# Second half of the one-hot test moved to ScalarE, sampled values stored channel-first, expert weights loaded and split elsewhere

**Trace summary.** The page is one execution under the profiler, slowest core; times in us unless marked ns, Lnnn a source line. Parts: engine busy times, 40 slices in busy tenths (PEclk is TensorE's granted clock), DMA queues, the critical chain, the costliest instruction groups (busy, mean ns, idle before and its releaser), DMA issues.

```text
span 1072.6 us, 14393 instructions
## 1 busy us (share of the span) xinstructions
PE 681.3 (64%) x4061; PEld 420.9 (39%) x4061; DVE 666.6 (62%) x1746; ACT 305.5 (28%) x695; POOL 428.8 (40%) x379
## 2 busy tenths in 40 slices
PE   4639679569567620488889647575774111599992
PEld 2214334224223310367774223233342111487882
DVE  1738899999997966444446524455462777543444
ACT  1012232222222312144444214242432001144440
POOL 2302222327217167700005596876510470366551
PEclk9969799789798855699996578797885555599997
DMA  7476454536365314133332100000002500011114
GB/s 203 172 227 197 148 199 148 185 128 221 102 220 178 109 35 117 56 97 110 111 85 59 28 17 25 23 22 20 11 1 68 187 0 0 23 40 43 43 36 131
DMA packets 83594, 102.55 MB, mean 96 GB/s; under 512 B 11288, under 2 KB 66014, under 8 KB 83295
## 3 DMA queue, kind: packets, MB, share of 16 engines
q1 hardware_dynamic: 61566, 80.76, 23.7%
q0 software_dynamic: 6592, 13.51, 4.5%
q10 hardware_dynamic: 15360, 7.34, 2.4%
HBM read 81.92 MB, written 19.66 MB: 95 GB/s over the span
## 4 chain that ended last, share of the span: by engine, by line
DVE 35%; PE 34%; POOL 12%; issue 10%; DMA 5%; ACT 2%; SPq 1%; DVEq 0%; POOLq 0%; ACTq 0%
DVE oh L1074 4%; DMA oh<-index 4%; PE PS L1826 3%; DVE ctok L1064 3%; PE PS L1804 3%; POOL yb L581 3%; PE PS L1809 3%; POOL xs L549 2%; PE PS L1634 2%; DVE oh L1073 2%; POOL qhi L604 2%; DVE pk L1087 2%; PE PS L1817 2%; DVE pkr L1037 2%; PE PS L1594 2%
## 5 line engine op out<-in xcount | busy, mean ns | idle before, releaser
L581 POOL DMA_INDIRECT yb<-ys,yrow x64 | 63.3, 989 | 144.8 <-DMA ys<-y 120.0
L549 POOL DMA_INDIRECT xs<-xn,row x64 | 74.8, 1169 | 47.9 <-DVE row L1034 29.8
L1529 PE MATMUL PS<-ident,gs 128*128 128x128 f32 x320 | 57.7, 308 | 54.9 <-ACT vv L723 54.9
L715 ACT COPY gs<-PS 128x512 f32<-128x512 f32 x80 | 46.9, 586 | 113.7 <-PE PS L1520 103.7
L1515 PE MATMUL PS<-oh,T 128*128 128x512 bf16 x240 | 74.8, 425 | 4.9 <-DVE oh L1073 4.9
L1520 PE MATMUL PS<-oh,T 128*32 128x512 bf16 x960 | 75.8, 425 | 0.3 <-issue 0.3
L544 POOL TENSOR_TENSOR vv<-vv,coef 128x1280 f32<-128x1280 f32 x16 | 38.7, 2417 | 92.4 <-DVE coef L1057 92.0
L1529 PEld LDWEIGHTS PS<-ident,gs 128*128 128x128 f32 x320 | 37.6, 154 | 94.7 <-issue 90.9
L1204 DVE TENSOR_REDUCE nmx<-PS 128x4 f32<-128x616 f32 x64 | 48.8, 794 | 40.3 <-PE PS L1675 40.0
L723 ACT COPY vv<-PS 128x256 f32<-128x256 f32 x80 | 30.0, 375 | 140.1 <-DVE pk L1087 133.4
L1074 DVE TENSOR_SCALAR oh<-oh,pcol 128x2048 bf16<-128x2048 bf16 x80 | 69.4, 867 | 0.0
(11 more groups left out here) (361 smaller groups left out, 1844.8 us busy)
## 6 DMA issues: line engine op xcount, KB each, us to landing
oh<-index SPq DMA_DIRECT2D x80, 512.0 KB
oh<-index SPq DMA_DIRECT2D x80, 128.0 KB
x<-xs SPq DMA_DIRECT2D x96, 64.0 KB, 1.9
ys<-y ACTq DMA_DIRECT2D x48, 128.0 KB, 2.1
w0r<-in_w SPq DMA_DIRECT2D x1, 3072.0 KB, 14.1
xs<-nil SPq DMA_DIRECT2D x1, 2048.0 KB
wg1r<-in_wg SPq DMA_DIRECT2D x8, 256.0 KB, 5.8
wu1r<-in_wu SPq DMA_DIRECT2D x8, 256.0 KB, 5.9
```

What stands on the lines that cost most here:

```text
L549: pool.indirect_dma_start(xs[:], bass.IndirectOffsetOnAxis(ap=row0[:, QT * b + t, k:k + 1], axis=0), xn1[:, b % 2, t, :], None).then_inc(s ...
L581: pool.indirect_dma_start(yb[:, b % 2, t, k, :], None, ys[:], bass.IndirectOffsetOnAxis(ap=yrow0[:, QT * b + t, k:k + 1], axis=0))\
L715: act.copy(gs[:, g % 2, :], PS[:, 5 + g % 2, :]).then_inc(s["g_ev"], 1)
L1529: last = pe.transpose(PS[:, PT_BANK[m % 2], t * P:(t + 1) * P], gs[:, m % 2, t * P:(t + 1) * P], ident[:])
```

**Starting point.**

| what | before |
|---|---|
| runs | 1061.83, 1067.35, 1072.75 us, median 1067.35 |
| the profiled execution: its time, its span | 1074.42 us, 1072.6 us |
| busy in the span: PE, DVE, ACT, POOL | 681.3, 666.6, 305.5, 428.8 us |
| index written; the first three one-hot loads issued | from 38.70 us; 40.34 to 43.73 us |
| load of `w0` (3072 KB) and `wd0` issued | 43.76 and 44.50 us |
| one-hot of step 3 made on DVE | 66.65 us |
| last `combine` ends, last `post` begins | 385.5 us |
| `w0h` made on ACT, `w0l` on DVE | 422.26 to 427.57, 427.61 to 434.17 us |
| first expert matmul work (turning a token tile) | 441.74 us |
| DVE busy from 500 to 520 us (first expert block) | 9.66 us |

**Reference program.**

```python
x = x + sampled_attention(ctx, ctx, layernorm(x))   # 16 heads of 8, 5 sample points a query and head, keys of 154 positions
x = x + experts_0(layernorm(x))                     # 32 experts, the best 4 of each token, silu(x w1) * (x w3) @ w2, width 96
x = x + attention_1(layernorm(x), ctx, ctx)         # softmax attention, then a norm with gamma and beta
x = x + experts_1(layernorm(x))                     # 8 experts, 2 a token, picked by 20 Sinkhorn rounds
```

```python
loc_x = mod(ref + off + loc, length)                # a position between two keys, for each query, head and point
ix = loc_x * key_len / (key_len - 1) - 0.5
x0 = floor(ix); dx = ix - x0
sk = 0.5 * ((1 - dx) * K[x0] + dx * K[x0 + 1])      # positions outside 0..153 give zero
sv = 0.5 * ((1 - dx) * V[x0] + dx * V[x0 + 1])
attn = softmax(q . sk / sqrt(8))                    # over the 5 points
ctx = sum(attn * sv)                                # over the 5 points
```

**Patch.**

- The tail one-hot is made by ScalarE with two activations (`relu(1 - |p - x|)`) instead of one VectorE comparison; the main one-hot stays.
- `vv` and `coef` change their layout, so that the ten values that `combine` sums lie next to each other; ScalarE's copy into `vv` now writes with a stride.
- `w0` and `wd0` are loaded before the index is written, not at step 2. The split into `w0h` is cut into 8 pieces in steps 44, 47, ..., 65 on ScalarE; the split into `w0l` into 4 pieces, two each in two slots of the last `post` on VectorE.
- The rows of results (`yrow0`), made in one go after the loop, are made in six pieces within the first expert block.
- The slots of `post` are packed: the last part, 27, is in slot 24.

```diff
...
 SCATTER_FIRST = 24
-POST_LAST = SCATTER_FIRST + QT - 1
+POST_SLOTS = {9: [9], 10: [10], 11: [11], 12: [13], 13: [14], 14: [15], 15: [16], 16: [17], 17: [19], 18: [20], 19: [21, 22],
+              20: [23], 21: [24], 22: [25], 23: [26], 24: [27]}
+POST_LAST = max(POST_SLOTS)
+HIGH_FIRST, HIGH_PIECES, LOW_PIECES = 44, 8, 4
 SLOTS_OH = 4
...
         pk = ssb("pk", [P, NK, 2, QT * GH, HD])
-        vv = ssb("vv", [P, 3, NK, 2, QT * GH, HD])
+        vv = ssb("vv", [P, 3, QT * GH, HD, NK, 2])
         pkr = ssb("pkr", [P, NK, 2, QT * GH])
...
         ee = ssb("ee", [P, NK, QT * GH])
-        coef = ssb("coef", [P, 2, NK, 2, QT * GH])
+        coef = ssb("coef", [P, 2, QT * GH, NK, 2])
         sm = ssb("sm", [P, 3, QT * GH])
+        def piece(n, pieces):
+            width = E0 * 2 * I0 // pieces
+            return slice(n * width, (n + 1) * width)
+
         def steps():
...
             preps = [(b + 1, n)] if b + 1 < B and n < PREP_SLOTS else []
-            posts = [(b - d, n + STEPS * (d - 1)) for d in (2, 1) if 0 <= b - d < B and n + STEPS * (d - 1) <= POST_LAST]
+            posts = [(b - d, part) for d in (2, 1) if 0 <= b - d < B for part in POST_SLOTS.get(n + STEPS * (d - 1), ())]
             return preps, posts
+            sp.dma_start(w0r[:], a["w0"]).then_inc(s["experts0_in"], 16)
+            sp.dma_start(wd0[:], a["wd0"]).then_inc(s["experts0_in"], 16)
+
             def store_index(b):
...
                 spread(g)
-                if g == 2:
-                    sp.dma_start(w0r[:], a["w0"]).then_inc(s["experts0_in"], 16)
-                    sp.dma_start(wd0[:], a["wd0"]).then_inc(s["experts0_in"], 16)
...
                 pool.wait_ge(s["vv_used"], NK * (q + 1))
-                w = coef[:, q % 2].rearrange("p k s q -> p (k s q)").unsqueeze(2).to_broadcast([P, NK * 2 * QT * GH, HD])
-                v = vv[:, q % 3].rearrange("p k s q c -> p (k s q) c")
+                w = coef[:, q % 2].rearrange("p q k s -> p q (k s)").unsqueeze(2).to_broadcast([P, QT * GH, HD, NK * 2])
+                v = vv[:, q % 3].rearrange("p q c k s -> p q c (k s)")
                 pool.tensor_tensor(v, v, w, ALU.mult).then_inc(s["vw_ready"], 1)
+            def tail_one_hot(g):
+                slot = g % SLOTS_OH
+                tail = oh[:, slot, GH, :]
+                act.wait_ge(s["oh_in%d" % slot], 32 * (g // SLOTS_OH + 1))
+                logs.link(act.activation(tail, tail, ACT.Abs, bias=pcol[:, 1:2], scale=-1.0))
+                act.activation(tail, tail, ACT.Relu, bias=pcol[:, 6:7], scale=-1.0).then_inc(s["oh_tail"], 1)
+
             act.preload_act_table_set("natural_log_exp_and_others")
...
                 prep(0, n)
+            for g in range(OH_LEAD):
+                tail_one_hot(g)
             for g in steps():
...
                     pt = PS[:, PT_BANK[m % 2], :].rearrange("p (q v s c) -> p v s q c", q=QT * GH, v=2, s=2)
-                    act.copy(vv[:, q % 3, k], pt[:, 1]).then_inc(s["vv_used"], 1)
+                    act.copy(vv[:, q % 3, :, :, k, :], pt[:, 1].rearrange("p s q c -> p q c s")).then_inc(s["vv_used"], 1)
                 if g > NK and g % NK == 2 and g < ALL_STEPS + NK:
...
                     act.activation(ee[:], sc[:], ACT.Exp, scale=0.5 * INV_SQRT).then_inc(s["sc_exp"], 1)
+                if g + OH_LEAD < ALL_STEPS:
+                    tail_one_hot(g + OH_LEAD)
                 preps, posts = parts(g)
...
                     post(b, n)
+                if g >= HIGH_FIRST and (g - HIGH_FIRST) % 3 == 0 and (g - HIGH_FIRST) // 3 < HIGH_PIECES:
+                    cols = piece((g - HIGH_FIRST) // 3, HIGH_PIECES)
+                    act.wait_ge(s["experts0_in"], 32)
+                    act.copy(w0h[:, cols], w0r[:, cols]).then_inc(s["experts0_high"], 1)
...
                 act.dma_start(xs[bass.ds(row, P)], nil[:]).then_inc(s["fill_out"], 16)
-            act.wait_ge(s["experts0_in"], 32)
-            act.copy(w0h[:], w0r[:]).then_inc(s["experts0_high"], 1)
...
                     norm_stats(c, NB, rows, "var1")
+                if b == B - 1 and n in (10, 15):
+                    dve.wait_ge(s["experts0_high"], HIGH_PIECES)
+                    for i in range(2):
+                        cols = piece((n == 15) * 2 + i, LOW_PIECES)
+                        dve.tensor_tensor(w0l[:, cols], w0r[:, cols], w0h[:, cols].bitcast(F32), ALU.subtract).then_inc(s["experts0_low"], 1)
                 if n == 14:
...
                 if n == 20:
-                    dve.reduce_sum(rbi[:], roh[:].rearrange("p t k e -> p t e k"), AX_X)
+                    c.link(dve.reduce_sum(rbi[:], roh[:].rearrange("p t k e -> p t e k"), AX_X))
+                    dve.tensor_copy(rmask[:, 0:QT, :], rbi[:]).then_inc(s["mask_ready"], 1)
                     c.link(dve.tensor_tensor(rtmp[:], roh[:], rsc[:].unsqueeze(2).to_broadcast([P, QT, K0, E0]), ALU.mult))
-                    dve.tensor_copy(rmask[:, 0:QT, :], rbi[:]).then_inc(s["mask_ready"], 1)
                 if n == 21:
...
                     mine = slice(b * QT, (b + 1) * QT)
-                    c.tick(dve.tensor_copy(chosen[:, mine, :], rif[:, :, 0:K0]))
                     c.link(dve.reduce_sum(rowf[:, mine, :], rtmp[:], AX_X))
                     dve.tensor_copy(row0[:, mine, :], rowf[:, mine, :]).then_inc(s["rows_made"], 1)
+                    c.tick(dve.tensor_copy(chosen[:, mine, :], rif[:, :, 0:K0]))
...
                 dve.wait_ge(s["sc_exp"], q + 1)
-                w = coef[:, q % 2]
+                w = coef[:, q % 2].rearrange("p q k s -> p k s q")
                 c.link(dve.reduce_sum(sm[:, 1, :], ee[:].rearrange("p k q -> p q k"), AX_X))
...
                 dve.reduce_sum(ctok[:, :, g * GH * HD:(g + 1) * GH * HD],
-                               vv[:, q % 3].rearrange("p k s (t j) c -> p t (j c) (k s)", t=QT), AX_X).then_inc(s["comb_done"], 1)
+                               vv[:, q % 3].rearrange("p (t j) c k s -> p t (j c) (k s)", t=QT), AX_X).then_inc(s["comb_done"], 1)
...
                 dve.wait_ge(s["oh_in%d" % slot], 32 * (g // SLOTS_OH + 1))
-                tail, main = oh[:, slot, GH, :], oh[:, slot, 0:GH, :]
-                dve.tensor_scalar(tail, tail, pcol[:, 1:2], None, ALU.is_equal).then_inc(s["oh_tail"], 1)
+                main = oh[:, slot, 0:GH, :]
                 dve.tensor_scalar(main, main, pcol[:, 0:1], None, ALU.is_equal).then_inc(s["oh_main"], 1)
-            shape = [P, NT * K0, E0]
             ids = chosen[:].rearrange("p t k -> p (t k)")
...
             c.link(dve.scalar_tensor_tensor(out=skip, in0=ends, scalar=-float(P), in1=ebase[:], op0=ALU.mult, op1=ALU.add))
-            c.link(dve.tensor_tensor(tsel[:], ids.unsqueeze(2).to_broadcast(shape), irow[:, 0:E0].unsqueeze(1).to_broadcast(shape), ALU.is_equal))
-            c.link(dve.tensor_tensor(tsel[:], tsel[:], skip.unsqueeze(1).to_broadcast(shape), ALU.mult))
-            c.link(dve.reduce_sum(ids, tsel[:], AX_X))
-            dve.tensor_tensor(yrow0[:].rearrange("p t k -> p (t k)"), back, ids, ALU.subtract).then_inc(s["yrows_made"], 1)
-            dve.wait_ge(s["experts0_high"], 1)
-            dve.tensor_tensor(w0l[:], w0r[:], w0h[:].bitcast(F32), ALU.subtract).then_inc(s["experts0_low"], 1)
+
+            def result_rows(n):
+                part = slice(n % 2 * (NT * K0 // 2), (n % 2 + 1) * (NT * K0 // 2))
+                shape = [P, NT * K0 // 2, E0]
+                if n // 2 == 0:
+                    c.link(dve.tensor_tensor(tsel[:, part], ids[:, part].unsqueeze(2).to_broadcast(shape),
+                                             irow[:, 0:E0].unsqueeze(1).to_broadcast(shape), ALU.is_equal))
+                if n // 2 == 1:
+                    c.link(dve.tensor_tensor(tsel[:, part], tsel[:, part], skip.unsqueeze(1).to_broadcast(shape), ALU.mult))
+                if n // 2 == 2:
+                    c.link(dve.reduce_sum(ids[:, part], tsel[:, part], AX_X))
+                if n == 5:
+                    dve.tensor_tensor(yrow0[:].rearrange("p t k -> p (t k)"), back, ids, ALU.subtract).then_inc(s["yrows_made"], 1)
+
...
                     dve.tensor_tensor(h0[:, m % 2], s0[:, m % 2], up, ALU.mult).then_inc(s["h0_ready"], 1)
+                if 16 <= m < 16 + 2 * 6 and m % 2 == 0:
+                    result_rows((m - 16) // 2)
                 if m >= 2:
...
             pe.wait_ge(s["table_in"], 1)
-            pe.wait_ge(s["experts0_high"], 1)
-            pe.wait_ge(s["experts0_low"], 1)
+            pe.wait_ge(s["experts0_high"], HIGH_PIECES)
+            pe.wait_ge(s["experts0_low"], LOW_PIECES)
```

**Outcome.** Run time went down by 2.9%.

The kernel after took 1035.33 us (median of 4 runs, 1029.36 to 1040.22), the kernel before, with one more run than above, 1066.86 us (1061.83 to 1072.75). The ratio is 0.9708 (95% interval 0.9657 to 0.9759), a gain of 31.5 us. Ratios are estimated from single executions, without those in a second, slower state that some kernels showed, so they are not exactly the quotients of the medians. The profiled executions have spans of 1035.7 and 1072.6 us. Of these 36.9 us, 30.9 had been gained when the first token tile of the expert block was turned; the other 6.0 us came behind the first expert block, in parts that the change doesn't touch. Over the nine kernels of the table, the stretch from the first token tile to the end took from 609.0 to 630.9 us in single executions. So small differences are read from the stages ahead of it, each from one trace.

What follows compares the result with a forecast made beforehand. The prediction took VectorE to bound the sampling loop, with a DMA stall ahead of it. It summed 1067 - 32 (loop) - 9 (stall) + 2 (expert block) = 1028 us, between 1008 and 1049 us 8 times in 10.

Steps and rivals of the forecast that it cites:

- The stall ahead of the fourth step: Before the sampling loop: loading the weights early fills an empty DMA stretch and gives back about 9 of 13 us.
- The freed time of VectorE: Sampling loop: 411 ns a step over 80 steps, 33 us, plus 16 sums 0.9 us shorter, 14 us.
- 32 of 47 us: Sampling loop: of 47 us taken off VectorE, 32 shorten the path; light steps are left to TensorE and the loads.
- the loads as a limit: Sampling loop: freed VectorE leaves light steps to TensorE and to the loads, so 32 of 47 us count.
- ScalarE's 2.2 us a step: Sampling loop: two activations, about 1.2 us, plus two copies, 586 and 375 ns; below the 3.3 us step expected.
- The rival that ScalarE becomes the pacer: Sampling loop: at 4.2 us a step, 32 us more, about 1090 us in all; slower by over 1% had chance 0.04.
- After the loop nothing is gained: Between loop and experts: no gain, since the weight split ended before the scatters, whose landing let the experts start.
- The expert block: 2 us lost: Expert block: the six pieces of result rows cost about 2 us, as VectorE is half idle there.

**Why the forecast time held and its largest term did not.**

The forecast was 1028 us: 32 us from the sampling loop, 9 from the start, 2 lost in the expert block, nothing behind the loop. Measured were 1035.33 us, against 1066.86 before. That the total came near is luck in part, because the errors went both ways: 6.4 us were gained in the loop, 15.0 at its start, 9.6 between the loop and the first token tile of the expert block.

The largest single cause that the traces show is the weight load taken out of the loop's first steps. Moved alone in the kernel before, it gave 1049.05 us against 1060.36, a ratio of 0.9862 (0.9826 to 0.9899), brought the loop's first product 14.1 us forward and the first token tile 12.3 us. Close behind it stands the tail comparison on ScalarE: put back on VectorE in the kernel after, the loop took 9.9 us more, the first token tile came 10.0 us later, and the ratio of the whole rose from 0.9708 to 0.9889. By whole times, which hold the stretch that varies between executions, the second would be the larger (0.018 against 0.014 of the ratio), so which of the two is ahead is not settled. The smaller parts, each put back alone in the kernel after, made the first token tile later by 4.9 us (split of the weights and result rows beside the scatters), 3.6 us (slots of `post` not packed) and 1.0 us (old layout). Together the five come to 31.8 us, against 30.9 from before to after.

**The stall ahead of the fourth step: right in kind, too small.** The forecast took back 9 of 13 us and held back the rest for a later index. The index was written at 38.77 us in place of 38.70, so nothing was lost there: the weights' traffic went into the stretch from 20 to 45 us, while the DMA engines had been at 0.03 from 30 to 40 us. The first product came 15.0 us earlier.

**The freed time of VectorE: over-counted. That 32 of 47 us lie on the path is the step that failed.** The loop from the first to the last product fell from 303.8 to 297.4 us, by 6.4. VectorE's busy time in it fell by 21.8 us, and its idle time rose by 15.5.

- The forecast priced the tail comparisons by the length of their records, 411 ns, 33 us in all. But the next record starts 0.26 us after theirs in the median: in the loop of before they held VectorE for 25.1 us. With 12.5 us from the shorter sums that makes some 38 us freed by the loop's 75 tail comparisons and 14 sums, in place of the 47 counted for all 80 and 16.
- The sum's shorter time is worth about 1 us. It runs beside GpSimd's weighing of the values, and the one-hot behind it is held until the weighing ends: nine main one-hots of 1.8 to 2.8 us in place of about 0.75, 13.5 us in all. With the sum back at 2.4 us only three are held, 5.0 us, and the loop is 0.8 us longer. With the weighing cut to almost nothing, none is held by it, and the loop falls by 15.4 us. In the Trainium skill, "SBUF — State Buffer", section "Who interferes with whom", VectorE and GpSimd share a pair of ports as an exclusive lock: a VectorE instruction in a two-port mode or, against a GpSimd read, with two inputs in SBUF contends for it, and a reduction never does. By that rule the trace agrees: beside the weighing the sum takes its 1.48 us, the bf16 comparison waits. So does a small product with both inputs in SBUF, which took 3.42 us once beside the weighing; its 15 runs in the loop took 8.5 us in place of 3.5.
- VectorE waits longer for index loads, 24.7 us in the loop in place of 12.4. A load starts only when the sample four steps back is done, so whatever VectorE does faster runs into it; with the weighing cut it is 33.0 us. The forecast named the loads as a limit, but priced them too low. Another 3.9 us are waits for the weighed values, and there were none before.
- The loop's start 14.1 us earlier, with nothing else changed, made the loop itself 1.8 us longer (305.6 us). What the pieces of `w0h` on ScalarE cost in the loop was not taken apart, nor what the packed parts of `post` add to it.

**ScalarE's 2.2 us a step: nearly right.** It is 2.4, with 722 ns an activation in place of about 600. The rival that ScalarE becomes the pacer, at about 1090 us, did not come: it is busy 186.83 of the loop's 297.5 us, and with the tail made ahead of the copy that waits for VectorE, the loop took 4.1 us more, not less.

**"After the loop nothing is gained": wrong, it is 9.6 us.** The forecast read from the trace that the split of the weights had ended before the scatters had, and took it for hidden. But the last scatter but one had been held by that very split: 6.36 us in place of 0.97, until 0.8 us after VectorE's subtraction. With the split and the result rows put back there alone, one scatter took 6.31 us again, and from the last batch's rows to the end of its scatters it took 4.1 us more. That is two thirds of the 6.2 us that the scatters gained; another 1.2 us went again when the slots of `post` were not packed. The other 3.5 us lie between the last product and the last batch's rows. With the slots not packed, 2.6 of them were gone, and with the old layout 0.4.

**The expert block: 2 us lost, by the forecast.** From the first token tile to the last down product it took 125.4 us before and 125.6 after: the six pieces are hidden.

**What to carry to other kernels.**

An engine that is over 90% busy says what to relieve, not what the relief is worth. Count an instruction from its start to the start of the next one, as records can overlap; then look at what runs beside the shortened instruction, here GpSimd's weighing, and at what stands next in line, here the loads. An operation that ends before the critical one need not be hidden if it runs beside it; compare the durations of the same instruction with and without it. And look first for a stretch in which every engine is idle and DMA is full: moving one load brought the first token tile 12.3 us forward here, while all the rest of the change made the loop 8.2 us shorter than with the load moved alone (305.6 to 297.4).

**What the runs showed of the hardware.**

- A comparison of 128x2048 bf16 on VectorE that starts while GpSimd multiplies two SBUF tiles of 1280 columns is held until about 0.5 us after GpSimd ends: 2.03 us in place of 0.79. A reduction in the same place takes 1.48 us, as it does elsewhere.
- An indirect scatter issued by GpSimd is held by an fp32 subtraction of VectorE with both inputs in SBUF: 6.31 and 6.36 us in place of 0.97. In the kernel before, two scatters beside fp32 `tensor_tensor` instructions of 2.29 us took 2.00 and 2.02 us, and one beside a reduction of 2.29 us took 0.97. In the Trainium skill, "SBUF — State Buffer", section "Who interferes with whom", descriptor making starves beside VectorE's two-port modes, and `tensor_tensor` is taken as not stalling it, which is called inferred; these two runs measured otherwise for this subtraction.
- A reduction of VectorE from 1280 to 128 values takes 2.36 us when the ten values that it adds lie far apart, and 1.48 us when they lie next to each other; ScalarE's copy that puts them so takes 17 ns more (375 to 392), and GpSimd's weighing beside the sum went from 2.42 to 2.71 us.
